# A feed-forward written as one stream over four batches, with its first weights and rows made beside the last group of the attention before it

### Which function is being tuned?

```python
B, S, D = 4, 512, 512                      # the run's sizes

def _L1_attn_ref(x, Wq, Wkr, Wdk, Wupk, Wupv, Wo):   # 32 heads of 128, 8 key heads, causal
    ...

def _L1_ffn_ref(x, w_gate, w_up, w_down):
    def ternary_dequant(W):
        scale = jnp.mean(jnp.abs(W))
        Wq = scale * jnp.clip(jnp.round(W / scale), -1.0, 1.0)
        return W + jax.lax.stop_gradient(Wq - W)
    def oct_ternary_linear(xp, W):
        Wq = ternary_dequant(W)
        M = jnp.einsum('jik,jod->koid', S_OCT, Wq)      # 8 x 8 blocks, each a signed copy
        return jnp.einsum('...id,koid->...ko', xp, M)
    xp = x.reshape(B, T, 8, D // 8)
    gate = oct_ternary_linear(xp, w_gate).reshape(B, T, -1)     # 1360 wide
    up = oct_ternary_linear(xp, w_up).reshape(B, T, -1)
    h = jax.nn.silu(gate) * up
    hp = h.reshape(B, T, 8, h.shape[-1] // 8)
    return oct_ternary_linear(hp, w_down).reshape(B, T, D)

x = x + _layernorm(_L0_attn_ref(_layernorm(x), ...))
x = x + _layernorm(_L0_ffn_ref(_layernorm(x), ...))
x = x + _layernorm(_L1_attn_ref(_layernorm(x), ...))
x = x + _layernorm(_L1_ffn_ref(_layernorm(x), ...))
return x
```

### Which lines change?

The feed-forward becomes one block over all four batches, without the loop and without barriers between batches; the transposes of the next rows stand between the down tiles, and the last rows are normalised, added and stored tile by tile. What ran between the attention's end and the first gate tile moves into the attention's last group, by a new class whose parts are called at the end of an engine's step `i` (0 is the group's first step): loads of the gate and up weights into the attention's raw weight buffers, sums of absolute values, the scales, the compact ternary gate and up weights, batch 0's two normalisations, and its transposes (steps 19 and 20, into the attention's last PSUM banks). `xT` replaces the feed-forward's own transposed rows. The raw down weights are loaded by 11 transfers at the start of the feed-forward's block instead of two, and VectorE's first piece of them waits for all 11. The helper that ends a stage clears its semaphores in one barrier for each contiguous run of numbers.

```diff
+class FeedForwardStart:
...
+    def on_sync(self, sp, i, free):
+        if i == 2:
+            free("q")
+            for h in range(2):
+                sp.dma_start(self.raw[0][h * 64:(h + 1) * 64, :], self.A["w_gate"]).then_inc(self.s_ld[0], 16)
+            free("kv")
+            sp.dma_start(self.raw[2], self.A["w_down_once"]).then_inc(self.s_ld[2], 16)
+        if i == 7:
+            free("o")
+            for h in range(2):
+                sp.dma_start(self.raw[1][h * 64:(h + 1) * 64, :], self.A["w_up"]).then_inc(self.s_ld[1], 16)
+        if i == 12:
+            sp.wait_ge(self.s_cp, 2)
+            sp.dma_start(self.xb[:, :, :], self.x2[0].rearrange("(t p) d -> p t d", p=P)).then_inc(self.s_x, 16)
+    def on_pool(self, pool, i):
+        if i == 9:
+            for k in range(3):
+                pool.wait_ge(self.s_am, k + 1)
+                j = (0, 2, 1)[k]
+                pool.partition_all_reduce(self.scale[:, j:j + 1], self.am[:, j:j + 1], P, RADD).then_inc(self.s_gm, 1)
+        if i in (15, 18):
+            n = (15, 18).index(i)
+            pool.wait_ge(self.s_ve, n + 1)
+            pool.tensor_tensor(self.rs, self.ve, self.C["mhalf"][:, 0:TT], ALU.pow).then_inc(self.s_rs, 1)
+        if i == 16:
+            pool.wait_ge(self.s_x, 16)
+            for t in range(TT):
+                pool.wait_ge(self.s_nd, t + 1)
+                pool.tensor_tensor(self.row(t), self.xb[:, t, :], self.nb[:, t, :], ALU.add).then_inc(self.s_ad, 1)
+    def on_vector(self, dve, i):
+        if self.ch is None:
+            self.ch = Chain(dve, self.s_dv)
+        ch, scale = self.ch, self.scale
+        GATE, UPW, DOWN = range(3)
+        def abs_sum(k, loads):
+            dve.wait_ge(self.s_ld[k], 16 * loads)
+            dve.tensor_reduce(self.am[:, k:k + 1], self.raw[k], AX.X, ALU.add,
+                              apply_absolute_value=True).then_inc(self.s_am, 1)
+        def statistics():
+            for t in range(TT):
+                ch.tick(dve.bn_stats(self.st[:, t, :], self.row(t)))
+            ch.settle()
+            for t in range(TT):
+                ch.tick(dve.bn_aggr(self.mv[:, t, :], self.st[:, t, :]))
+            ch.settle()
+            dve.tensor_scalar(self.ve, self.mv[:, :, 1], EPS, None, ALU.add).then_inc(self.s_ve, 1)
+        def normalise(n, done):
+            dve.wait_ge(self.s_rs, n)
+            for t in range(TT):
+                dve.tensor_scalar(self.nb[:, t, :], self.row(t), self.mv[:, t, 0:1], self.rs[:, t:t + 1],
+                                  ALU.subtract, ALU.mult).then_inc(done, 1)
+        def ternary(k):
+            raw, above, n = self.raw[k], self.above[k], 4 * OH
+            dst = self.compact[k].rearrange("p c o -> p (c o)")
+            for h in range(2):
+                c = slice(h * n, (h + 1) * n)
+                ch.settle()
+                ch.tick(dve.tensor_scalar(above, raw[:, c], self.half[:, k:k + 1], None, ALU.is_gt))
+                ch.settle()
+                ins = dve.scalar_tensor_tensor(dst[:, c], raw[:, c], self.nhalf[:, k:k + 1], above, ALU.is_lt,
+                                               ALU.subtract)
+                if h == 0:
+                    ch.tick(ins)
+            ins.then_inc(self.s_cp, 1)
+        if i == 4:
+            abs_sum(0, 2)
+            abs_sum(2, 1)
+        if i == 8:
+            abs_sum(1, 2)
+        if i == 9:
+            dve.wait_ge(self.s_gm, 3)
+            ch.tick(dve.tensor_scalar(scale[:, 0:2], scale[:, 0:2], 0.5 / (OH * D), None, ALU.mult))
+            ch.tick(dve.tensor_scalar(scale[:, 2:3], scale[:, 2:3], 1.0 / (OH * D), None, ALU.mult))
+            ch.settle()
+            ch.tick(dve.tensor_scalar(self.half[:, :], scale[:, :], 0.5, None, ALU.mult))
+            ch.tick(dve.tensor_scalar(self.nhalf[:, :], scale[:, :], -0.5, None, ALU.mult))
+            ch.tick(dve.tensor_scalar(self.kup[:, :], scale[:, GATE:GATE + 1], 16.0, TINY, ALU.mult, ALU.max))
+            ch.settle()
+            ch.tick(dve.tensor_tensor(self.cdn[:, :], self.kup[:, :], scale[:, UPW:UPW + 1], ALU.mult))
+            ch.settle()
+            ch.tick(dve.reciprocal(self.kup[:, :], self.kup[:, :]))
+            ch.tick(dve.tensor_tensor(self.cdn[:, :], self.cdn[:, :], scale[:, DOWN:DOWN + 1], ALU.mult))
+        if i in (10, 11):
+            ternary(i - 10)
+        if i in (14, 17):
+            if i == 17:
+                dve.wait_ge(self.s_ad, TT)
+            statistics()
+        if i == 15:
+            dve.wait_ge(self.s_cp, 2)
+            normalise(1, self.s_nd)
+        if i == 18:
+            normalise(2, self.s_xn)
+    def turn(self, pe, t, out):
+        pe.wait_ge(self.s_xn, t + 1)
+        for k in range(KT):
+            ins = pe.transpose(out[:, k * P:(k + 1) * P], self.nb[:, t, k * P:(k + 1) * P], self.C["ident"][:, :])
+        ins.then_inc(self.s_tf, 1)
+    def high(self, act, t, bank):
+        act.wait_ge(self.s_tf, t + 1)
+        act.activation(self.xT[0][:, :, t * P:(t + 1) * P], bank[:, :].rearrange("p (k c) -> p k c", c=P),
+                       ACT.Copy).then_inc(self.s_th, 1)
+    def low(self, dve, t, bank):
+        dve.wait_ge(self.s_th, t + 1)
+        dve.tensor_tensor(self.xT[1][:, :, t * P:(t + 1) * P], bank[:, :].rearrange("p (k c) -> p k c", c=P),
+                          self.xT[0][:, :, t * P:(t + 1) * P], ALU.subtract).then_inc(self.s_tl, 1)
...
-        raw_kv = sc.sb("raw_kv", [P, KT, WK])
+        raw_kv = F.raw_kv
...
+        def turned(n):
+            return {NH + 3: [("t", 0), ("t", 1)], NH + 4: [("t", 2), ("t", 3)]}.get(n, [])
...
+                def raw_free(kind):
+                    last = {"q": ("q", G1 - 1, 3), "kv": ("v", G1 - 1, 0), "o": ("o", G1 - 1, 0)}[kind]
+                    sp.wait_ge(s_wl, piece_no[last] + 1)
...
+                    if n >= PG * (G1 - 1):
+                        F.on_sync(sp, n - PG * (G1 - 1), raw_free)
...
+                    if n >= PG * (G1 - 1):
+                        F.on_pool(pool, n - PG * (G1 - 1))
...
+                    for u in turned(n):
+                        F.turn(pe, u[1], take(u))
...
+                    for u in turned(n):
+                        F.high(act, u[1], bank_of(u))
...
+                    if n >= PG * (G1 - 1):
+                        F.on_vector(dve, n - PG * (G1 - 1))
+                    for u in turned(n):
+                        F.low(dve, u[1], bank_of(u))
...
+                for k in range(HT - 1):
+                    sp.dma_start(raw_down[:, k, :], A["w_down"][k * P:(k + 1) * P, :]).then_inc(s_dl, 16)
+                sp.dma_start(raw_down[0:HID - full, HT - 1, :], A["w_down"][full:HID, :]).then_inc(s_dl, 16)
+                sp.dma_start(sgn[:, :, :], A["sgn_dn"]).then_inc(s_sg, 16)
+                load_x(1)
+                for b in range(B):
+                    if b >= 1:
+                        sp.wait_ge(s_fin, TT * b)
                         sp.dma_start(out[b - 1].rearrange("(t p) d -> p t d", p=P), yb[:, :, :]).then_inc(s_out, 16)
...
+                for b in range(B):
+                    if b >= 1:
+                        pe.wait_ge(s_tl, TT * b)
+                    for m in range(HT):
+                        gate_and_up(b, m)
                     for t in range(TT):
...
+                        if b < LAST and t in (2, 3):
+                            transpose(b + 1, 2 * t - 4)
+                            transpose(b + 1, 2 * t - 3)
+                        down(b, t)
...
+                def ternary_down(k):
+                    w = width(k)
+                    dve.wait_ge(s_dl, 16 * HT)
+                    if k:
+                        dve.wait_ge(s_tm, k)
+                    ch.tick(dve.tensor_scalar(above[0:w, :], raw_down[0:w, k, :], F.half[0:w, DOWN:DOWN + 1], None,
+                                              ALU.is_gt))
+                    ch.settle()
+                    dve.scalar_tensor_tensor(td[0:w, k, :], raw_down[0:w, k, :], F.nhalf[0:w, DOWN:DOWN + 1],
+                                             above[0:w, :], ALU.is_lt, ALU.subtract).then_inc(s_tm, 1)
...
+                def front(b):
+                    def sums(tiles, ready):
                         for t in tiles:
+                            if ready:
+                                dve.wait_ge(s_ad, TT * (b - 1) + t + 1)
+                            statistics(1, t, row(b, t))
+                    def first_variance():
+                        sums((2, 3), False)
+                        variance(1)
+                    def first_normed():
+                        if b >= 2:
+                            dve.wait_ge(s_tf, TT * (b - 1))
+                        normalise(("a", b), lambda t: nb[:, t, :], lambda t: row(b, t), s_nd)
+                    def second_variance():
+                        dve.wait_ge(s_nd, TT * b)
+                        sums((2, 3), True)
+                        variance(1)
+                    def second_normed():
```

(104 more changed lines are left out.)

560 lines of the change are left out of this document (225 added, 335 removed).

### Where does the old version spend its time?

How to read it: one execution, slowest core, us unless ns; L and a number is a source line. 1 busy time by engine, 2 the same in 40 slices (tenths; PEclk the granted TensorE clock), 3 DMA queues, 4 the chain that set the end, 5 groups by cost and what they waited for, 6 DMA issues and landing times. The chain is left out here.

```text
span 2480.1 us, 46366 instructions
## 1 busy us (share of the span) xinstructions
PE 2095.3 (84%) x17280; PEld 1245.0 (50%) x17280; DVE 1771.5 (71%) x3733; ACT 1379.1 (56%) x3030; POOL 1004.0 (40%) x927
## 2 busy tenths in 40 slices
PE   7576778778664799999999999999999999667997
PEld 3254555555432455555555555555555556323443
DVE  5487878888754577777777777777777777585554
ACT  3354555555542676766676676666766777251221
POOL 1066676677751333433343334333434343012221
PEclk9798888998786899999999999999999999878999
DMA  5101110101013244334433344344334333410000
GB/s 218 37 13 29 29 32 10 47 13 43 2 35 106 44 82 93 80 65 90 82 73 82 82 90 82 65 90 82 66 84 84 65 67 65 93 58 18 34 17 34
DMA packets 394668, 153.65 MB, mean 62 GB/s; under 512 B 363008, under 2 KB 373888, under 8 KB 392400
## 3 DMA queue, kind: packets, MB, share of 16 engines
q1 hardware_dynamic: 394448, 150.73, 26.7%
HBM read 48.69 MB, written 11.53 MB: 24 GB/s over the span
## 5 line engine op out<-in xcount | busy, mean ns | idle before, releaser
L1434 POOL TENSOR_TENSOR q_in_sbuf<-q_in_sbuf,sinq 128x512 f32<-128x512 f32 x128 | 231.4, 1808 | 688.1 <-ACT q_in_sbuf L1562 581.4
L1574 ACT ACTIVATE xp<-xp,nm 128x128 f32<-128x128 f32 (+3 forms) x512 | 281.3, 550 | 354.2 <-DVE nm L1653 354.2
L784 ACT ACTIVATE weights<-bank,unit 128x512 f32<-128x512 f32 x320 | 210.4, 687 | 272.0 <-PE bank L587 270.8
L1624 DVE SCALAR_TENSOR_TENSOR probs_lo<-xp,rl,probs_hi 128x128 f16<-128x128 f32 (+3 forms) x512 | 263.8, 577 | 109.5 <-ACT probs_hi L1539 109.5
L508 POOL CAST weights_hi<-weights 128x1024 f16<-128x1024 f32 (+1 forms) x192 | 211.1, 1113 | 160.2 <-ACT weights L784 142.6
L1653 DVE CUSTOM_DVE_ANT_0 xp<-bank,mask,cs 128x128 f32<-128x128 f32 (+3 forms) x512 | 250.7, 548 | 0.0
L1539 ACT ACTIVATE probs_hi<-xp,rl 128x128 f16<-128x128 f32 (+3 forms) x512 | 244.0, 549 | 0.7 <-DVE rl L1673 0.7
L1458 PE MATMUL bank<-xT_hi,wq_hi 128*128 128x512 f16 x512 | 196.1, 383 | 46.2 <-DVE yacc L1668 39.0
L1458 PE MATMUL bank<-p1T_hi,v_hi 128*128 128x128 f16 x1280 | 224.7, 221 | 3.1 <-DMA p1T_lo<-probs_lo 3.1
L1458 PE MATMUL bank<-p1T_hi,v_lo 128*128 128x128 f16 x1280 | 224.6, 221 | 0.0
L1458 PE MATMUL bank<-p1T_lo,v_hi 128*128 128x128 f16 x1280 | 224.5, 221 | 0.0
(11 more groups left out here) (307 smaller groups left out, 5732.8 us busy)
## 6 DMA issues: line engine op xcount, KB each, us to landing
raw_q<-in_wq SPq DMA_DIRECT2D x8, 1024.0 KB, 5.4
raw_o<-in_wo SPq DMA_DIRECT2D x8, 1024.0 KB, 5.5
x_front<-in_x SPq DMA_DIRECT2D x4, 1024.0 KB, 5.7
q_stack<-q_hi SPq DMA_DIRECT2D x256, 16.0 KB, 1.8
xb<-in_x SPq DMA_DIRECT2D x4, 1024.0 KB, 5.3
x_before<-x_scratch SPq DMA_DIRECT2D x4, 1024.0 KB, 5.6
wup<-in_wup SPq DMA_DIRECT2D x3, 1024.0 KB, 11.2
fused_scratch<-fused SPq DMA_DIRECT2D x12, 256.0 KB, 2.9
```

Of the source, the lines that this page charges most:

```text
L784: act.activation(px[:, p % 2, i, :], bank_of(("x", p, i))[:, :], ACT.Exp, scale=unit[:, 0:1]).then_inc(s_ed, 1)
L1434: pool.tensor_tensor(qs[:, i % 2, :], qs[:, i % 2, :], rope["sink" if u[0] == "k" else "sinq"][:, :], ALU.mult).then_inc(s_rot, 1)
L1574: ins = act.activation(x, x, ACT.Exp, scale=-1.0, bias=nm[:, m % 3, t:t + 1], accum_out=ls[:, m % 3, t:t + 1])
L1624: ins = dve.scalar_tensor_tensor(pr[1][:, m % 2, c], xp[:, m % 3, c], rl[:, m % 3, t:t + 1], pr[0][:, m % 2, c], ALU.mult, ALU.subtract)
```

### How long did it take before?

| | |
|---|---|
| time, median of 3 | 2476.23 us (2471.93 to 2476.74) |
| profiled execution, its own time | 2481.93 us |
| its span | 2480.1 us |
| mean granted TensorE clock | 0.932 |
| TensorE matmuls | 2095.3 us busy, 84% |
| VectorE | 1771.5 us busy, 71% |
| ScalarE | 1379.1 us busy, 56% |
| GpSimd | 1004.0 us busy, 40% |

### What was expected?

It took TensorE to bound the attention's last group and VectorE to pace the start-up and first batch. Removing 58 us and adding 9 gave 49 us less; it expected 2428 us, range 2412 to 2446.

### Faster or slower?

Run time went down by 1.6%.

The changed kernel takes 2436.77 us (median of 4, 2433.14 to 2437.93), the kernel before 2476.48 us in the same comparison: ratio 0.9839, 95% interval 0.9821 to 0.9857, 39.7 us less. The forecast was 2428 us with a range of 2412 to 2446 us.

A forecast was written before the change was run, and what follows sets the result against it.

The forecast's parts named there:

- The start: Last yacc to first hidden block, 43.8 us: only barrier, copies and one gate and up tile remain, about 9 us; 35 go.
- The attention: Attention's last 25 steps: added VectorE work and transposes, statistics before probs_lo, and the wait for GpSimd's sums cost 9 us.
- most of the 22 us of VectorE work fits VectorE's idle time: Attention's last 25 steps: most of some 22 us of moved VectorE work fits idle time, 5 us in 20.
- its sums named in the forecast: Attention's last group: VectorE waits for GpSimd's three sums in one step, counted within the 9 us added.
- The stream: Feed-forward from the first hidden block: gains of 2 us, 7 us, 8 us and 6 us over its four stretches.
- Batch 0's hidden tiles: First to last hidden block, 46.4 us: VectorE loses about 6 us of work, stops about 4; net 2 go.
- the wait for the down weights: First batch: all down weights load behind the barrier, 2.8 MB land some 12 us in; VectorE stops about 4 us.
- The way from there to batch 1: Batch 0's last hidden block to batch 1's first, 35.8 us: 29 without barrier, less the wait for rows; 7 go.
- Batches 1 and 2: Feed-forward's batches 1 and 2, 65.3 us each: 61 without the barrier; 8 us go.
- the end: From 2413.03 to the end of the span, 67 us: 61 with the last rows normalised tile by tile; 6 go.
- The way to slower: Attention: VectorE's in-order waits hold up scores some 6 us in each of ten steps, giving 2485 us; slower 0.04.

### Why the forecast held as a whole, and where it was wrong

The change brought 39.7 us (2476.48 to 2436.77 us). The main cause is the feed-forward as one stream: from its first hidden tile to the end it takes 251.0 us instead of 280.0, 28.9 us less, and with the preparation put back behind the attention alone the kernel still took only 2443.64 us (ratio 0.9880, interval 0.9851 to 0.9909). The preparation beside the attention's last group brings the rest, 7 to 10 us by the medians and 12 by the traces: the start falls from 43.8 to 9.6 us, and the attention pays 22.0 us for it.

**The start: right.** It was said that only a barrier, some copies and one gate and up tile must remain between the attention and the first hidden tile, 9 us for 43.8. It was 9.6 us.

**The attention: wrong, 22.0 us instead of 9.** The step that failed is "most of the 22 us of VectorE work fits VectorE's idle time", and with it the reading that the group is bound by TensorE, busy for all of a 20 us stretch. The idle 5 us in 20 was taken for free room. It is not: VectorE runs its queue in order, and its idle time is waits within the step for ScalarE (1.15 us at the exponentials, 1.12 at probs_hi, 0.30 at the outputs' high part). VectorE's busy time and these waits together are the step: 7.15 + 2.57 us in one of 9.71 us, and 5.96 + 2.57 in one of 8.52 in which TensorE is busy for only 5.77 us. So it was VectorE with its waits that set the pace. A piece put at the end of a step fills the one wait behind it and no more; the rest lengthens the step. The steps show it one by one: 1.56 us of reduction cost 0.27 us, 3.9 us of thresholds 3.7 (of which 1.0 because probs_lo behind them took 2.94 instead of 1.94 us). In all VectorE's busy time in the last group grew by 30.7 us, from 115.3 to 145.9, more than the 22 us that the forecast counted, and its idle time took up only 8.7 of them, falling from 54.0 to 45.4. With the pieces cut to 8 columns the last group was 10.9 us shorter, so about half of the 22 is this. With most pieces cut in two, one half at either of the two longer waits, the last group was 10.6 us shorter and the kernel took 2422.08 us; 5.5 us of that is idle time filled, and 5.1 is VectorE's operations running shorter, at other places beside GpSimd.

**GpSimd: its sums named in the forecast, its additions and the loads not, and all far too cheap.** The other 11.1 us stay when VectorE's pieces are made narrow. Three steps carry them. In one, VectorE waits for GpSimd's sums over the partitions; in that run GpSimd stood for 6.58 us before them and 6.66 us behind. In the second, GpSimd's four additions held VectorE up: four normalisations of 8 columns took 2.95 us and probs_lo 4.02 instead of 1.94. In the third, the new loads run beside an earlier such pause of GpSimd. With the loads two steps later, the sums replaced by local multiplications and the additions on VectorE, the kernel took 2428.56 us: these steps fell from 13.21, 12.55 and 13.18 us to 10.40, 9.13 and 9.13, one grew from 7.92 to 9.11, and the group was 8.2 us shorter. That the loads go with the longer pause is no accident of one run: it was 7.03 to 7.44 us in the four profiles with the loads at that place and 5.82 to 5.92 in the three without. How they lengthen it is not shown.

The pauses of 5.87 and 7.74 us around the sums in the changed kernel have no cause among the waits, and an instruction MODIFY_POOL_CONFIG stands at the start of either, at 2057.8 us for a sum at 2063.47 and at 2064.6 us for a product at 2072.35. The Trainium skill, GPSIMD Engine Reference, section Instruction dispatch, says that the first call of a freshly loaded kernel pays about 6 us for loading its code, with no instruction to be seen for it. The lengths agree, 5.87 to 7.74 us over three runs on either side of the sums; here it is paid both on the way to the sums and on the way back. The Trainium skill, SBUF — State Buffer, section SBUF: two separate sides, says that GpSimd and VectorE, in some of its operations, share a port pair as a lock held for a whole instruction. The eight-column normalisations that lasted 2.95 us agree with that; no run here tells a lock from another way of sharing.

**The stream: right in kind, 29 us instead of 23.** Batch 0's hidden tiles gained 6.0 instead of 2 us; the wait for the down weights, put at 4 us, was 1.77. The way from there to batch 1 gained 3.3 instead of 7, since the second normalisation of the next rows now stands in it: TensorE waited 5.5 us for the rows at its first transpose, and its granted clock was at 1.2 GHz from 2239 to 2245 us, at the end of that wait and behind it. Batches 1 and 2 gained 13.2 instead of 8 and the end 6.4 instead of 6. Barriers put back between the batches cost 8.1 us at the three boundaries (2443.08 us in all). The other 21 us are the lighter first batch, the last rows tile by tile, and transposes that no longer stand between the gate and the down product: from the last hidden tile to the last y_out batch 2 needs 20.8 us, 24.9 before. These parts are read from the traces and were not run one by one.

The forecast had no term for TensorE's clock, and the trace shows one. Of the 28.9 us, 22.1 is time for which TensorE no longer stands (17.6 us instead of 39.6) and 6.9 is the same 1088 matmuls taking less time. In the kernel before, the granted clock fell to 1.2 GHz for some 3 us behind a gap between batches 0 and 1, between 1 and 2, and before batch 2's down product, 1.7 to 2.0 us longer each time than the same stretch without such a fall, 5.5 us together. In the changed kernel it stays at 2.4 GHz from 2246 to 2434 us, where TensorE is busy for 182.9 of the 188 us. Not every gap lowers it: with barriers put back it fell behind one of three gaps of 2 us.

**The way to slower** was VectorE's waits and pieces costing 6 us in each of ten steps. The mechanism is real, its size was not: eight steps lost 0.3 to 4.7 us each. Ten steps of 6 us would also have eaten the 58 us of gains and 2 us more, 2478 us; the 2485 us given for it do not follow.

So the sum held because two errors met, and that is luck: 13 us too little for the attention, 6 us too little for the stream's gain. The terms added up to 49 us, the forecast was 48 and the change 40; with the measured terms the same sum gives 41. A chance of 0.94 was given to faster. The direction is sure, but if faster is to mean by 2% or more, it was too much: the forecast's own 2428 us is 1.9% below the kernel before, and the measured time 1.6%.

### What carries over to other kernels?

Idle time of an engine that works in order is room only at its own waits: before moving work beside a pipeline, add the engine's busy time and its waits over one step. If they give the step's length, that engine sets the pace, whatever another engine's busy share says. Then list the waits by length, cut the work into pieces no longer than one of them, and put each piece right before one; what is longer is paid nearly one to one. Here 34 us of start-up cost 22. Look for the second engine in what is moved: a change of operation kind on GpSimd, loads beside it and a few additions on it cost about half of that. And look at the plain part of a change first: one stream over the batches gave more than twice what the overlap did, 28.9 us against 12.3 by the traces.

### What did the runs show of the hardware?

- GpSimd pauses before and after a sum over the partitions when it otherwise does two-input arithmetic: 6.58 and 6.66 us in one run, 6.00 and 7.38 in another, 5.87 and 7.74 in the changed kernel, where an instruction MODIFY_POOL_CONFIG stands at the start of the pause. With plain multiplications in place of the sums there was neither.
- Loads of 1 MB issued beside such a pause went with a longer one: 7.03 to 7.44 us in four profiles with them, 5.82 to 5.92 in three without. What of the loads does it is not shown.
- While GpSimd made four 128x512 float32 additions (4.99 us), four VectorE operations on 8 columns took 2.95 us in all; on 512 columns without GpSimd beside them they took 1.90 us.
- A barrier between batches cost 2.15 us where TensorE's granted clock stayed at 2.4 GHz (5.60 against 3.45) and 3.84 us where it fell to 1.2 GHz behind the gap. All three gaps were about 2 us long, and it fell behind one of them.
